# Keys out of PSUM at once, finished in SBUF with a table: five shared banks, heads projected side by side, router with the values

## The chip, the cores and the metric

The kernel runs on all 8 cores of one Trainium2 chip, each with its own 256 of the 2048 query rows, all without exchange. The time is device microseconds of the slowest core.

## The reference, cut to what matters

One transformer block on 2048 tokens of 128 features: 16 heads of 64, and a routed feed-forward part of 8 experts.

```python
xn = _layernorm(x)
q, k, v = split(xn @ w_qkv.T)                       # 16 heads of 64
fenc = fourier @ w_fproj.T + b_fproj                # [2048, 64], the same for every head
q = q * cos + rotate_half(q) * sin + fenc
k = k * cos + rotate_half(k) * sin + fenc
attn = softmax(q @ k.T * 64 ** -0.5)
attn_out = (attn @ v) @ w_out.T + b_out
logits = xn @ w_router.T                            # 8 experts, the best 2 of each token
hidden = silu(xn @ w_gate.T)
y = sum(combine[:, e:e + 1] * (hidden @ w_down[e].T) for e in range(8))
return x + attn_out + y
```

`fenc` depends on the position alone. `logits` are needed for all 2048 tokens on each core, since an expert's capacity counts the tokens before.

## The kernel before, in words

**Work.** Heads go in 8 pairs (`PAIRS`). The keys of one pair lie as 128 rows (two heads of 64) by 2048 columns and are made in 4 chunks of 512. Scores have keys as rows and the core's 256 queries as columns. A turn is two blocks of 128 keys for both heads; a pair has 8 turns, the kernel 64. In each turn PE makes the scores (`S`, 16 matmuls: high and low parts of keys and queries, and the row maximum subtracted through a `share` matmul), ScalarE (ACT) takes the exponentials (L601), and at each even turn PE multiplies the two turns before with the values (`O`, into `oT`). GpSimd (POOL) adds the probabilities up for the denominator (`add_up`, L301, 128x1024, seven a pair) and adds the two halves at a pair's end (`fold`, L307). For the last pair VectorE (DVE) does both.

**Ahead of a pair's scores** stand: the keys (`kk`: three matmuls into one of two banks `k_bank`; on DVE times the swapped sine table into `k_sin`, L823, and times cosine back into the same bank, L824), a DMA that swaps the rows of `k_sin` into `k_turn`, the waves (`kf` on PE: `fenc` of this chunk by one matmul onto the same bank), the turned half added on DVE (L831), the high part cast on ACT (`kh`, L666) and the low part on DVE (`kl`, L837), which frees the bank. Then the row maximum of this pair's scores: 16 matmuls (`mx`) of 512 columns, each reduced by DVE (L848), `mneg`, and `mq`, the maximum turned to columns by small matmuls. The queries (`qp` on PE, two products on DVE, two sums and the low part on POOL), and the values for two pairs at a time (`v`, 8 fills of two blocks, copied by ACT).

**Banks.** Of the eight PSUM banks the scores have two, `oT` one, `k_bank` two. The other three are the `ring`: each fill (`mx`, `v`, `qp`, `mq`, `den`, `pj`, `lg`, `ct`, `ex`, `hd`) takes the next of the three, and waits until its last content was read.

**After a pair:** `den` (sums over rows, by matmuls with `ones`), its reciprocal on DVE, and `pj`: the projection with `wo`, one head after the other, each added to `acc` by DVE (L892).

**Experts.** The router's logits are fills `lg` 0 to 3 at turns 51, 53, 55, 55, each of 12 matmuls with 8 columns. From turn 56 on DVE ranks the experts (`lt`, `rank`), PE counts places (`ct`), and four fills `ex` do the down projection at turns 59 and 61.

**Order.** All engines go through one list `EVENTS` and take what is theirs. It is made of `START` (written out by hand, up to the first scores) and `make_plan`, in which each event of a pair has a turn relative to the pair's first, as `KEYS_AT` for `kk`. Every engine is in order, so a wait of one event stops all behind it on that engine. All DMAs are on the queue of SyncE (SP).

## Time and profile before

| | us |
|---|---|
| median of 3 runs (lowest, highest) | 314.27 (313.27, 315.62) |
| the profiled execution | 314.43 |
| its span on the slowest core (core 1) | 312.6 |
| spans of all cores | 307.5 to 312.6 |
| granted TensorE clock, mean by core | 0.948 to 0.969 of full |
| busy: PE, DVE, POOL, ACT | 281.4, 205.6, 157.9, 129.7 |

The span runs from the first to the last instruction, so some 1.8 us of the execution lie around it. Busy times of different engines overlap. Times in the trace count from the span's start; the first scores (turn 0) begin at 49.66 us.

### The profile page before, as it was taken

How to read it: one execution, taken by the hardware profiler on the slowest of the kernel's cores; microseconds unless marked ns; L12 is line 12 of the kernel's file. 1: busy time of each engine (PE TensorE's matmuls, PEld its weight loads, DVE VectorE, ACT ScalarE, POOL GpSimd, SP SyncE). 2: the span in 40 equal slices, each digit the busy share in tenths (PEclk: the TensorE clock that was granted, in tenths of full speed). 3: DMA queues.
4: the chain of work that ended last, by engine and by line, in shares of the span. 5: the costliest groups of instructions: out<-in, count | busy, mean ns of one | idle time of the engine just before them, and what ended most of it. 6: DMA issues, size and time to landing. Idle time of an engine off the chain costs nothing.

```text
span 312.6 us, 6403 instructions; the slowest of 8 cores (307.5 to 312.6 us)
## 1 busy us (share of the span) xinstructions
PE 281.4 (90%) x2494; PEld 209.2 (67%) x2494; DVE 205.6 (66%) x421; ACT 129.7 (41%) x202; POOL 157.9 (50%) x101
## 2 busy tenths in 40 slices
PE   7577987799898999999999999999999999997994
PEld 7454555567676767776777677767676777864653
DVE  1854655667667886788678677766876676067582
ACT  1457342325353444354534553364435334231211
POOL 0242202356747685778568856885697657400000
PEclk9978999699999999999999999999999999697899
DMA  6992002501224121112111311131111110000000
GB/s 119 300 283 107 0 1 61 142 17 36 59 60 156 34 63 35 36 34 61 34 36 36 77 32 30 43 77 31 30 45 34 35 29 8 2 0 2 0 2 18
DMA packets 10573, 17.21 MB, mean 55 GB/s; under 512 B 2630, under 2 KB 4264, under 8 KB 10288
## 3 DMA queue, kind: packets, MB, share of 16 engines
q1 hardware_dynamic: 10544, 16.81, 20.5%
q8 instruction: 20, 0.33, 0.5%
q14 instruction: 9, 0.07, 0.1%
HBM read 9.33 MB, written 0.13 MB: 30 GB/s over the span
## 4 chain that ended last, share of the span: by engine, by line
PE 71%; DVE 9%; ACT 6%; DMA 4%; POOL 3%; issue 3%; SPq 1%; DVEq 0%; ACTq 0%
PE ring L383 22%; PE scores_at L383 21%; PE oT L383 17%; PE k_bank L383 11%; DMA probs<-in_x 3%; DVE mparts L848 3%; POOL sums L301 2%; ACT probs L601 2%; DVE acc L892 1%; ACT v L689 1%; ACT probs L639 1%; DMA k_turn<-k_sin 1%; SPq L314 1%; DVE cos L751 1%; DVE k_bank L831 1%
## 5 line engine op out<-in xcount | busy, mean ns | idle before, releaser
L301 POOL TENSOR_TENSOR sums<-sums,probs 128x1024 f32<-128x1024 f32 x42 | 100.2, 2387 | 37.8 <-ACT probs L601 37.1
L848 DVE TENSOR_REDUCE mparts<-ring 128x1 f32<-128x512 f32 x128 | 82.4, 685 | 52.4 <-PE ring L383 51.1
L601 ACT ACTIVATE probs<-scores_at 128x1024 f32<-128x1024 f32 x64 | 65.8, 1027 | 77.5 <-PE scores_at L383 75.5
L383 PE MATMUL oT<-probs,v 128*64 128x256 f32 x512 | 64.1, 393 | 0.0
L383 PEld LDWEIGHTS oT<-probs,v 128*64 128x64 f32 x512 | 34.6, 140 | 22.0 <-issue 8.1
L383 PE MATMUL scores_at<-qh,kh 64*128 64x256 f32 x256 | 43.5, 337 | 3.5 <-ACT probs L601 3.5
L383 PEld LDWEIGHTS scores_at<-qh,kh 64*128 64x128 f32 x256 | 24.8, 190 | 18.4 <-issue 9.9
L383 PE MATMUL ring<-kh,qh 64*128 64x512 f32 x128 | 28.4, 438 | 9.6 <-DVE acc L892 4.0
L383 PE MATMUL scores_at<-ql,kh 64*128 64x256 f32 x256 | 36.8, 284 | 0.0
L383 PE MATMUL scores_at<-mq,share 64*128 64x256 f32 x256 | 36.8, 284 | 0.0
L383 PE MATMUL scores_at<-qh,kl 64*128 64x256 f32 x256 | 36.7, 283 | 0.0
L666 ACT CAST kh<-k_bank 128x512 fp32r<-128x512 f32 x32 | 18.8, 587 | 40.7 <-DVE k_bank L831 38.2
L301 POOL TENSOR_TENSOR sums<-probs 128x1024 f32<-128x1024 f32 x7 | 16.7, 2385 | 21.4 <-ACT probs L601 21.4
L383 PEld LDWEIGHTS scores_at<-ql,kh 64*128 64x128 f32 x256 | 25.2, 193 | 0.1
L383 PEld LDWEIGHTS scores_at<-qh,kl 64*128 64x128 f32 x256 | 25.0, 192 | 0.0
L383 PEld LDWEIGHTS scores_at<-mq,share 64*128 64x128 f32 x256 | 25.0, 191 | 0.0
L831 DVE TENSOR_TENSOR k_bank<-k_bank,k_turn 128x512 f32<-128x512 f32 x28 | 19.4, 692 | 7.3 <-DMA k_turn<-k_sin 4.7
L383 PEld LDWEIGHTS ring<-kh,qh 64*128 64x128 f32 x128 | 12.5, 185 | 17.1 <-issue 6.2
L824 DVE TENSOR_TENSOR k_bank<-k_bank,cos 128x512 f32<-128x512 f32 x32 | 22.0, 689 | 0.8 <-PE k_bank L383 0.8
L689 ACT COPY v<-ring 128x512 f32<-128x512 f32 x32 | 18.6, 588 | 8.9 <-PE ring L383 8.8
L921 POOL TENSOR_TENSOR wl<-w_raw,wh 128x384 fp32r<-128x384 f32 (+1 forms) x8 | 8.6, 1070 | 22.0 <-ACT wh L628 22.0
L383 PE MATMUL ring<-wvh,xh 128*128 128x256 f32 x64 | 19.5, 305 | 0.0
(136 smaller groups left out, 453.3 us busy)
## 6 DMA issues: line engine op xcount, KB each, us to landing
k_turn<-k_sin SPq DMA_DIRECT2D x112, 64.0 KB, 2.1
w_raw<-in_w SPq DMA_DIRECT2D x6, 192.0 KB, 2.6
probs<-in_x SPq DMA_DIRECT2D x4, 256.0 KB, 7.1
cos<-in_cos SPq DMA_DIRECT2D x4, 256.0 KB, 7.6
sin<-in_sin SPq DMA_DIRECT2D x4, 256.0 KB, 9.1
swapped<-in_swapped SPq DMA_DIRECT2D x1, 1024.0 KB, 12.7
wd<-in_wd SPq DMA_DIRECT2D x1, 1024.0 KB, 5.3
probs<-in_four SPq DMA_DIRECT2D x4, 196.0 KB
```

The lines of the kernel that those rows point to most:

```text
L301: eng.tensor_tensor(to, to if n > 1 else old, new, ALU.add).then_inc(summed, 1)
L314: sp.dma_start(dst, src).then_inc(s, 16)
L383: return pe.matmul(o, l, r, start=start, stop=stop, skip_group_check=True)
L601: act.activation(probs[:, t % SLOTS, :, :, :].rearrange("p a b c -> p (a b c)"), scores_at[:, :, :].rearrange("p a b -> p (a b)"), ACT.Exp ...
L639: ins = act.activation(x[:, b, :], x[:, b, :], ACT.Identity, scale=stats[:, 2, b:b + 1], bias=stats[:, 3, b:b + 1])
L666: act.copy(kh[p % 2][:, CHUNK * c:CHUNK * (c + 1)], k_banks[n % 2][:, :]).then_inc(k_high_done, 1)
L689: act.copy(v[g % 2][:, V_BLOCKS * s:V_BLOCKS * (s + 1), :], to[:, :]).then_inc(emptied["act"], 1)
L751: ins = dve.tensor_tensor(beats[:, :, e, some], gates[:, :, some], this, op)
L824: dve.tensor_tensor(k, k, cos[:, at], ALU.mult).then_inc(k_roped, 1)
L831: dve.tensor_tensor(k, k, k_turns[n % 2][:, :], ALU.add).then_inc(k_summed, 1)
L848: dve.tensor_reduce(mparts[:, OWN_BLOCKS * h + i_q, c:c + 1], to[:, :], AX.X, ALU.max).then_inc(emptied["dve"], 1)
L921: pool.tensor_tensor(wl[p % 2][:, some], w_raw[:, some], wh[p % 2][:, some].bitcast(F32), ALU.subtract).then_inc(wl_done, 1)
```

## The change

1. **Keys.** `kk` of pairs 1 to 7 is now `kp`, a fill like the others: DVE reads it twice, into `k_sin` (L892) and into one of three SBUF tensors `k_cos` (L895), and the bank is free. POOL adds the table `fenc` (`kw`, L996), DVE adds the turned half (`ka`, L902), ACT casts the high part from `k_cos`, DVE makes the low part (`kl`, L908). The waves matmul goes for these pairs.
2. **Table.** `fe` was one fill of the core's own 256 columns. It is now four of 512, at `START`, turn 0 and twice turn 1.
3. **Five shared places.** When pair 0's keys are done, the two `k_bank` join the ring; `make_places` says which bank each fill has and whose reading it waits for.
4. **Projection.** Both heads of `pj` are issued alternately, each into its own bank. `mq` has two matmuls over all 128 rows from `mwide`, which ACT makes by two copies (`me`).
5. **Router.** Its 8 columns are joined to the last value group, which has one block in a fill (16 fills of 264 columns, each read by two ACT copies). `lg` goes, as do its DMA and its high and low part.
6. **Who does what.** `fold` of all pairs and `wl` of pairs 2 to 7 go from POOL to DVE; the last pair's adds, but for one, from DVE to POOL.
7. **Order.** Keys two turns earlier, maxima one earlier, exp table load and casts of the queries later, the last `wd` load later, `START` rewritten.

```diff
-KEYS_AT, FIRST_KEYS_AT = (-11, -9, -7, -5), (-9, -8, -7, -5)
-WAVES_AT, FIRST_WAVES_AT = (-9, -7, -5, -3), (-8, -7, -5, -3)
-LEFT_AT, FIRST_LEFT_AT = (-8, -6, -4, -2), (-7, -6, -4, -2)
+KEYS_AT, FIRST_KEYS_AT = (-13, -11, -9, -7), (-9, -8, -7, -6)
+WAVES_AT, FIRST_WAVES_AT = (-12, -10, -8, -6), (-8, -7, -6, -5)
+TURNED_AT, FIRST_TURNED_AT = (-10, -8, -6, -4), (-7, -6, -4, -3)
+LEFT_AT, FIRST_LEFT_AT = (-9, -7, -5, -3), (-6, -5, -3, -2)
...
+def make_places():
+
+    slot, before, free = {}, {}, [(n, None) for n in range(RING_SLOTS)]
+    for ev in EVENTS:
+        if ev in (("kn", 0, CHUNKS - 2), ("kn", 0, CHUNKS - 1)):
+            free.append((RING_SLOTS + ev[2] % 2, ev))
+        elif in_ring(ev):
+            slot[ev], before[ev] = free.pop(0)
+            free.append((slot[ev], ev))
+    return slot, before
...
+                elif kind == "kp":
+                    _, p, c = ev
+                    w, at = slice(P * K, P * (K + 1)), slice(CHUNK * c, CHUNK * (c + 1))
+                    if c == 0:
+                        pe.wait_ge(wl_done, p + 1)
+                    last = three(to[:, :], wh[p % 2][:, w], wl[p % 2][:, w], xh[:, at], xl[:, at])
...
+                elif kind == "ka":
                     _, p, c = ev
-                    n = CHUNKS * p + c
-                    if p == 0:
-                        act.wait_ge(k_waved, n + 1)
-                    else:
-                        act.wait_ge(k_summed, n + 1 - CHUNKS)
+                    n = CHUNKS * (p - 1) + c
+                    act.wait_ge(k_summed, n + 1)
                     if p >= 2:
                         act.wait_ge(scores_done, TURNS * (p - 2) + 2 * c + 2)
-                    act.copy(kh[p % 2][:, CHUNK * c:CHUNK * (c + 1)], k_banks[n % 2][:, :]).then_inc(k_high_done, 1)
+                    act.copy(kh[p % 2][:, CHUNK * c:CHUNK * (c + 1)], k_coss[n % COSS][:, :]).then_inc(k_high_done, 1)
...
+                elif kind == "kp":
                     _, p, c = ev
...
+                    dve.tensor_tensor(k_sins[n % 2][:, :], to[:, :], swapped[:, at], ALU.mult).then_inc(k_sined, 1)
+                    if n >= COSS:
+                        dve.wait_ge(k_rest_done, n - COSS + 1)
+                    dve.tensor_tensor(k_coss[n % COSS][:, :], to[:, :], cos[:, at], ALU.mult).then_inc(emptied["dve"], 1)
+                elif kind == "ka":
                     _, p, c = ev
-                    n = CHUNKS * p + c
-                    k = k_banks[n % 2][:, :]
-                    dve.wait_ge(k_waved, n + 1)
-                    dve.wait_ge(turn_here[n % 2], 64 * ((n - CHUNKS) // 2 + 1))
+                    n = CHUNKS * (p - 1) + c
+                    k = k_coss[n % COSS][:, :]
+                    dve.wait_ge(k_fenced, n + 1)
+                    dve.wait_ge(turn_here[n % 2], 64 * (n // 2 + 1))
                     dve.tensor_tensor(k, k, k_turns[n % 2][:, :], ALU.add).then_inc(k_summed, 1)
                 elif kind == "kl":
                     _, p, c = ev
...
-                    dve.tensor_tensor(kl[p % 2][:, at], k_banks[n % 2][:, :], kh[p % 2][:, at].bitcast(F32), ALU.subtract).then_inc(k_rest_done, 1)
+                    dve.wait_ge(k_high_done, CHUNKS * p + c + 1)
+                    dve.tensor_tensor(kl[p % 2][:, at], k_coss[n % COSS][:, :], kh[p % 2][:, at].bitcast(F32), ALU.subtract)\
+                       .then_inc(k_rest_done, 1)
...
-                if kind == "S" and ev[1] < TURNS * (PAIRS - 1):
+                if kind == "S" and ev[1] < ALL - 2:
                     add_up(pool, ev[1])
...
+                elif kind == "kw":
+                    _, p, c = ev
+                    n = CHUNKS * (p - 1) + c
+                    k = k_coss[n % COSS][:, :]
+                    if p == 1:
+                        wait_read(pool, ("fe", c))
+                    wait_read(pool, ("kp", p, c))
+                    pool.tensor_tensor(k, k, fenc[:, CHUNK * c:CHUNK * (c + 1)], ALU.add).then_inc(k_fenced, 1)
```

**DVE, from the maxima of turn 32 on.** In the order before (`kl` is the low part, L831 the turned half, `k_sin` and `k_bank` the two products of the next chunk):

```order
L848 TENSOR_REDUCE mparts<-ring 128x1 x2
L837 TENSOR_TENSOR kl<-k_bank,kh 128x512
L848 TENSOR_REDUCE mparts<-ring 128x1 x2
L831 TENSOR_TENSOR k_bank<-k_bank,k_turn 128x512
L823 TENSOR_TENSOR k_sin<-k_bank,swapped 128x512
L824 TENSOR_TENSOR k_bank<-k_bank,cos 128x512
L848 TENSOR_REDUCE mparts<-ring 128x1 x2
L880 RECIPROCAL inverse<-ring 128x4
L837 TENSOR_TENSOR kl<-k_bank,kh 128x512
L892 SCALAR_TENSOR_TENSOR acc<-ring,inverse,acc 128x128 x4
L848 TENSOR_REDUCE mparts<-ring 128x1 x2
```

And now (L902 the turned half, L908 the low part, L892 and L895 the products, L351 the fold):

```order
L920 TENSOR_REDUCE mparts<-k_bank 128x1
L920 TENSOR_REDUCE mparts<-ring 128x1
L902 TENSOR_TENSOR k_cos<-k_cos,k_turn 128x512
L908 TENSOR_TENSOR kl<-k_cos,kh 128x512
L920 TENSOR_REDUCE mparts<-k_bank 128x1
L920 TENSOR_REDUCE mparts<-ring 128x1
L351 TENSOR_TENSOR sums<-sums 128x2x256
L892 TENSOR_TENSOR k_sin<-ring,swapped 128x512
L895 TENSOR_TENSOR k_cos<-ring,cos 128x512
L920 TENSOR_REDUCE mparts<-k_bank 128x1
L920 TENSOR_REDUCE mparts<-ring 128x1
```

The low part stood a turn behind the sum, with maxima between; it follows the sum directly. Both, and the fold, now name two tensors of SBUF as their inputs.

**POOL, one pair.** Before, from the fold (L307) of the pair ahead to the last add (L301) of its own:

```order
L307 TENSOR_TENSOR sums<-sums 128x2x256
L301 TENSOR_TENSOR sums<-probs 128x1024
L301 TENSOR_TENSOR sums<-sums,probs 128x1024 x2
L921 TENSOR_TENSOR wl<-w_raw,wh 128x384
L301 TENSOR_TENSOR sums<-sums,probs 128x1024 x2
L932 TENSOR_TENSOR q_sum<-q_sum,q_turn 128x256
L934 TENSOR_TENSOR q_sum<-q_sum,fenc 128x256
L938 TENSOR_TENSOR ql<-q_sum,qh 128x256
L301 TENSOR_TENSOR sums<-sums,probs 128x1024 x2
```

And now, from the pair's first add on (L340 are the adds, L996 the table):

```order
L340 TENSOR_TENSOR sums<-probs 128x1024
L996 TENSOR_TENSOR k_cos<-k_cos,fenc 128x512
L340 TENSOR_TENSOR sums<-sums,probs 128x1024 x2
L1007 TENSOR_TENSOR q_sum<-q_sum,q_turn 128x256
L1009 TENSOR_TENSOR q_sum<-q_sum,fenc 128x256
L996 TENSOR_TENSOR k_cos<-k_cos,fenc 128x512
L340 TENSOR_TENSOR sums<-sums,probs 128x1024 x2
L1013 TENSOR_TENSOR ql<-q_sum,qh 128x256
L996 TENSOR_TENSOR k_cos<-k_cos,fenc 128x512
L340 TENSOR_TENSOR sums<-sums,probs 128x1024 x2
L996 TENSOR_TENSOR k_cos<-k_cos,fenc 128x512
L340 TENSOR_TENSOR sums<-probs 128x1024
```

A table addition now stands ahead of every second add; the fold and the weights are gone.

**ACT, from the exponentials of turn 32 on.** Before, and then now (`probs` are the exponentials, `kh` the high part of the keys):

```order
L601 ACTIVATE probs<-scores_at 128x1024
L698 COPY o_raw<-oT 128x256
L601 ACTIVATE probs<-scores_at 128x1024
L666 CAST kh<-k_bank 128x512
L689 COPY v<-ring 128x512
L601 ACTIVATE probs<-scores_at 128x1024 x2
L666 CAST kh<-k_bank 128x512
```

```order
L654 ACTIVATE probs<-scores_at 128x1024
L762 COPY o_raw<-oT 128x256
L718 CAST kh<-k_cos 128x512
L654 ACTIVATE probs<-scores_at 128x1024
L750 COPY v<-ring 128x512
L654 ACTIVATE probs<-scores_at 128x1024
L684 CAST wh<-w_raw 128x384
L718 CAST kh<-k_cos 128x512
```

In both the cast of the high part stands between two exponentials. It stood behind those of the odd turn, and stands behind those of the even one.

## Rows read from the trace of the kernel before

**Rows 1.** The page: the span, and busy time by engine.

```profile
span 312.6 us, 6403 instructions; the slowest of 8 cores (307.5 to 312.6 us)
...
PE 281.4 (90%) x2494; PEld 209.2 (67%) x2494; DVE 205.6 (66%) x421; ACT 129.7 (41%) x202; POOL 157.9 (50%) x101
```

**Rows 2.** Windows: from:to us, length, busy (instructions) of PE, PEld, DVE, ACT, POOL, clock.

```profile
49.66:62.16 12.50, 8.67 (x57) 6.79 (x56) 6.43 (x11) 4.01 (x6) 4.53 (x4) 0.78 0.46 122
...
49.66:84.50 34.84, 28.81 (x239) 22.05 (x240) 20.20 (x34) 13.46 (x20) 18.61 (x13) 0.90 0.28 71
...
204.72:235.00 30.28, 28.95 (x287) 21.86 (x288) 22.42 (x41) 14.31 (x22) 21.98 (x14) 1.00 0.18 43
...
235.00:264.05 29.05, 28.03 (x283) 21.22 (x285) 20.23 (x36) 11.94 (x17) 19.29 (x9) 1.00 0.12 29
...
264.05:270.15 6.10, 5.38 (x50) 5.00 (x47) 1.46 (x3) 1.58 (x3) 4.63 (x3) 0.84 0.01 3
...
270.15:303.26 33.11, 30.92 (x231) 19.88 (x230) 20.92 (x59) 8.43 (x11) 0.00 (x0) 0.82 0.00 0
```

**Rows 3.** Timeline of PE in a steady pair: start, length, instruction, idle before.

```profile
153.12 0.49 PE L383 MATMUL k_bank<-four,wf 98*128 98x512 f32 x1
...
153.45 0.40 PE L383 MATMUL k_bank<-xh,wh 128*128 128x512 f32 x1
...
159.67 0.71 PE L383 MATMUL ring<-wo,o_raw 64*128 64x128 f32 x8
...
160.97 0.50 PE L383 MATMUL ring<-kh,qh 64*128 64x512 f32 x2 [0.59 <-DVE acc L892]
```

**Rows 4.** Instruction groups of POOL and DVE by shape: busy, mean ns, idle.

```profile
L301 POOL TENSOR_TENSOR sums<-sums,probs 128x1024 f32<-128x1024 f32 x42 | 100.2, 2387 | 37.8 <-ACT probs L601 37.1
...
L307 POOL TENSOR_TENSOR sums<-sums 128x512 f32<-128x512 f32 x7 | 8.9, 1275 | 0.5
...
L921 POOL TENSOR_TENSOR wl<-w_raw,wh 128x384 fp32r<-128x384 f32 x7 | 7.0, 1004 | 13.8 <-ACT wh L628 13.8
...
L831 DVE TENSOR_TENSOR k_bank<-k_bank,k_turn 128x512 f32<-128x512 f32 x28 | 19.4, 692 | 7.3 <-DMA k_turn<-k_sin 4.7 <-PE k_bank L383 2.6
```

**Rows 5.** Timeline of core 0: DVE's L731, and POOL beside it.

```profile
12.19 0.16 DVE L731 SCALAR_TENSOR_TENSOR stats<-mean_var,stats 128x4 f32<-128x4 f32 x1
...
21.89 0.73 POOL L938 TENSOR_TENSOR ql<-q_sum,qh 128x256 fp32r<-128x256 f32 x1 [0.52 <-ACT qh L679]
...
22.13 0.17 DVE L729 RECIPROCAL stats<-stats 128x4 f32<-128x4 f32 x1
...
22.33 0.31 DVE L731 SCALAR_TENSOR_TENSOR stats<-mean_var,stats 128x4 f32<-128x4 f32 x1
```

**Rows 6.** Timelines of core 2, then core 1: DVE's L735, POOL's weights.

```profile
7.19 2.06 DVE L735 TENSOR_SCALAR probs<-probs,mean_var,stats 128x128 f32<-128x128 f32 x4
...
8.53 1.12 DVE L735 TENSOR_SCALAR probs<-probs,mean_var,stats 128x128 f32<-128x128 f32 x4
...
9.37 1.53 POOL L921 TENSOR_TENSOR wl<-w_raw,wh 128x512 fp32r<-128x512 f32 x1 [8.19 <-ACT wh L628]
```

**Rows 7.** Timeline of PE around turns 0 to 2.

```profile
53.55 0.39 PE L383 MATMUL scores_at<-qh,kh 64*128 64x256 f32 x2 [1.56 <-ACT probs L601]
...
57.95 0.80 PE L383 MATMUL k_bank<-xh,wh 128*128 128x512 f32 x1 [1.52 <-DVE kl L837]
```

**Rows 8.** Timeline of PE from turn 55 on.

```profile
265.89 0.66 PE L383 MATMUL ring<-ident,mneg 128*64 128x128 f32 x8 [0.72 <-DVE mneg L853]
...
269.87 0.35 PE L383 MATMUL ring<-wr_high,xl 128*128 128x8 f32 x1
...
272.15 3.34 PE L383 MATMUL oT<-probs,v 128*64 128x256 f32 x16
...
285.98 3.78 PE L383 MATMUL ring<-wd,hT 128*128 128x512 f32 x4 [0.73 <-DVE acc L892]
...
294.89 5.42 PE L383 MATMUL ring<-wd,hT 128*128 128x512 f32 x12
```

More of the change, by code:

```diff
@@ L115, in make_plan @@
         b = TURNS * p
-        last = p == PAIRS - 1
+        first, last = p == 1, p == PAIRS - 1
         at(cols, b + TURNS, "oc", p)
-        at(cols, b + TURNS - last, "fold", p)
-        at(cols, b + (TURNS if last else DEN_AT), "den", p)
-        at(full, b + WEIGHTS_AT, "wh", p)
-        at(full, b + WEIGHTS_AT, "wl", p)
+        if last:
+            at(full, ALL - 1, "fold", p)
+            at(cols, ALL, "dn")
+            at(cols, ALL, "den", p)
+        else:
+            at(full, b + FOLD_AT, "fold", p)
+            at(cols, b + DEN_AT, "den", p)
         if p >= 2:
-            at(full, b + NEXT_WEIGHTS_AT - TURNS if p > 2 else 0, "wn", p)
-        for s, c, i in FIRST_MAX_AT if p == 1 else MAX_AT:
+            at(full, max(b + NEXT_WEIGHTS_AT, 0), "wn", p)
+            at(rows, b + WEIGHTS_AT, "wh", p)
+            at(cols, b + WEIGHTS_AT, "wl", p)
+        for s, c, i in FIRST_MAX_AT if first else MAX_AT:
             for ev in mx_events(p, c, i):
@@ L279, in wait_read, with wait_free @@
             eng.wait_ge(emptied[r], count)
+        def wait_free(eng, ev):
+            old = BEFORE[ev]
+            if old is not None and old[0] == "kn":
+                eng.wait_ge(k_low_done, old[2] + 1)
+            elif old is not None:
+                wait_read(eng, old)
         def sum_count(t):
@@ L438, in waves, with folded_sums @@
                 return mm(to, wf[0:FROWS, :], four[0:FROWS, at], start=False, stop=False)
+            def folded_sums(p, to, stop):
+                pe.wait_ge(folded, p + 1)
+                for i_q in range(OWN_BLOCKS):
+                    for h in range(2):
+                        last = halves(to[:, 2 * i_q + h:2 * i_q + h + 1], sums[:, p % 2, h, 0, P * i_q:P * (i_q + 1)], ones[:, 0:1],
+                                      start=(i_q == 0 and h == 0), stop=stop)
+                return last
             def fill(ev):
@@ L527, in fill @@
                     p = ev[1]
-                    pe.wait_ge(folded, p + 1)
-                    final = p == PAIRS - 1
-                    for i_q in range(OWN_BLOCKS):
-                        for h in range(2):
-                            last = halves(to[:, 2 * i_q + h:2 * i_q + h + 1], sums[:, p % 2, h, 0, P * i_q:P * (i_q + 1)], ones[:, 0:1],
-                                          start=(i_q == 0 and h == 0), stop=not final)
-                    if final:
-                        pe.wait_ge(exp_done, ALL)
+                    if p < PAIRS - 1:
+                        last = folded_sums(p, to, True)
+                    else:
                         for j in range(TURN):
@@ L995 @@
     }
-    order = ["x", "w", "wv", "wf", "wo", "bo", "wr", "wg", "wd", "cos", "sin", "swapped", "four", "ident", "tri", "earlier"]
+    order = ["x", "w", "wv", "wf", "wo", "bo", "wg", "wd", "cos", "sin", "swapped", "four", "ident", "tri", "earlier"]
     feeds = []
```

269 lines of the change are left out of this document (142 added, 127 removed).

## Prediction

> **What bounds the kernel now.** I read the page first. The reader sees that PE is busy for 90% of the span and every other engine for at most two thirds [rows 1]. Next came the windows by stage, cut where the last scores of each head pair begin [rows 2]. A turn is two blocks of keys, a pair is eight turns. Between 84.5 and 235.0 us five pairs follow each other, 30.0 us each in three of them and 0.3 more in the first and the last, of which the last is shown. In each PE is busy for 29.0 us at full clock, DVE for 22.4 and POOL for 21 to 22. So this half of the span is PE's. Three places are not. Turns 0 to 7 (49.66 to 84.5) take 34.8 us, and in the first 12.5 of them PE works for 8.7 us at a granted clock of 0.78. The step from the last scores of pair 6 to the first of pair 7 (264.05 to 270.15) takes 6.1 us. Turns 56 to 63 take 33.1 us at a granted clock of 0.82 [rows 2].
>
> **What leaves PE.** In a steady pair four waves matmuls go. One starts at 153.12 and the next matmul at 153.45, so each is worth 0.33 us: 1.3 us a pair [rows 3]. The projection of both heads takes eight matmuls in 0.71 us; side by side it can take between half of that and all of it, and I take 0.25 us off. The 0.59 us that PE waited behind it for DVE goes, because five places instead of three stand ready [rows 3]. The maximum as 4 wide passes instead of 8 half ones I put at nothing; what the eight take bounds it, and comes with turn 55 below. The rest of PE's work, 29.0 - 1.3 - 0.25 = 27.4 us, would be the new period if nothing else took over.
>
> **What DVE and POOL get.** POOL gets four table additions of 128x512. The fold has that shape and took 1275 ns; POOL loses this fold and the low part of the weights, 1004 ns [rows 4]. By its instructions (seven adds of 2.39, three query ones of 0.73, and those two) it has 21.2 us now, so 21.2 + 5.1 - 2.3 = 24.0 us of 30. DVE gets the two for about 0.7 and 0.5 us (its 512-wide sum takes 0.69), so 22.4 + 1.2 = 23.6 us [rows 2, 4]. Neither number alone reaches 27.4.
>
> But the kind of the DVE instructions changes. The sum with the turned half and the low part of the keys read one operand from PSUM; now both come from SBUF, as for the fold and the weights: ten such instructions a pair. The trace of before shows what such instructions do beside POOL, in small places at its start. On core 0 the L731 instruction, with two small SBUF inputs, takes 0.16 us while POOL is idle, and 0.31 when it begins at 22.33 under a POOL subtraction that ends at 22.62: it ends at 22.64. The one-input reciprocal of 0.17 us in front of it, under the same POOL instruction, shows nothing [rows 5]. On core 2 four one-input scalings in SBUF (L735) take 2.06 us beside POOL's weights, against 1.12 on core 1, and on core 1 it was POOL that came second: 1.53 us, where the fold of the same width takes 1.28 [rows 4, 6]. I read this as one port that is held for most of an instruction.
>
> The Trainium skill says so too: "SBUF — State Buffer", section "Who interferes with whom", has it that a VectorE instruction with two SBUF inputs contends with a GpSimd instruction that reads SBUF, and that the later one waits until the earlier is done. By that rule the trace agrees for L731; without it the steady period would be the 27.4 us above.
>
> The price, by rows: on the port lie POOL's 24.0 us and ten DVE instructions of about 0.55 us, 29.5 us a pair, against 30.0 now. That is the lower end for a pair. For two turns the order gives a loop in which each step waits for the one before: POOL's add of the odd turn 2.4 (DVE reads maxima and new keys meanwhile), the table addition 1.25, DVE's sum 0.55, POOL's add of the even turn 2.4, DVE's low part 0.55: 7.15 us, 28.6 for four. It gains some 1.8 where one turn of eight has no add, and loses about 2.2 for POOL's three query instructions (0.73 us each) and up to 2.4 each for the fold and the weights, which may come upon an add: 28.6 - 1.8 + 2.2 + 1.8 = 30.8 us. ScalarE passes this on: the cast of the high keys stands ahead of the next exponentials in its queue, the scores of the turn after wait for those, and so PE waits. The upper end is 33.5 us, if POOL takes the port whenever both wait (DVE then sits out two adds, 2.4 more in a third to a half of the four loops). I take 30.8: five pairs cost 5 x 0.8 = +4.0 us, from a range of -3 to +17.5. So the 1.3 + 0.6 + 0.25 us that PE saves in a pair become idle time of PE.
>
> **Turns 0 to 7.** PE waited 1.56 us before the second scores, for exponentials that stand behind the cast of the queries, and 1.52 us before the third keys, for a DVE instruction on the first; the third scores began only at 62.1, where the short window ends, 8.5 us after the second [rows 2, 7]. The casts now stand a turn later, and new keys need only one of five places. With both waits and the half clock behind them gone, I put turns 0 to 7 at 34.8 - 5.0. Against that stand three more table matmuls (1.0 us), one chunk of keys more and the same port. Ahead of turn 0 one value fill goes, the maxima find two more places, and two small copies come: I estimate -2. Together -5.5 us, bounds -1 and -9, the 9 being all that PE sat idle and half-clocked in the short window (12.5 - 8.7, and 5 for the clock) and nothing paid back.
>
> **Turns 48 to 55.** Their last new keys come two turns earlier, 24 router matmuls leave (the other 24, below, take 3.6 us, half of it at half clock, so about 2.6), and from turn 53 DVE has only maxima. 29.05 becomes about 26.5: -2.5 us, bounds 0 and -4.
>
> **264.05 to 270.15.** Here the other 24 router matmuls stand between the maximum's last and the last of them, which starts at 269.87: 3.6 us [rows 8]. Their eight columns go along with the values of the last group. The maximum is a turn earlier, so PE's wait of 0.72 us for it goes too. (The eight matmuls of the maximum take 0.66 us here, the bound on what four wide ones save or cost in a pair.) 6.1 becomes 1.9 us: -4.2, bounds -3.3 and -4.5.
>
> **Turns 56 to 63.** The clock had fallen under the router matmuls and was half for turn 56: the values of two turns took 3.34 us, of which half would be 1.7, and the scores, just ahead, lost about 0.9 [rows 8]. It fell again after PE waited for DVE around the places of the experts (the last of these waits was 0.73 us), and the first down projection took 3.78 us where twelve like its four take 5.42 [rows 8]. The first fall should go. The second depends on DVE's routing chain, some 8 us long. It no longer waits for the router, but POOL now makes five of this pair's adds, and the chain's comparisons have two SBUF inputs: each add that comes first costs it up to 2.4 us. I keep the second fall: -2 us, bounds +2 and -6.
>
> **The end** (303.26 on): the projection's 0.25 us and half a microsecond before the last exponentials: -0.7, bounds 0 and -1.5.
>
> **Sum:** -5.5 + 4.0 - 2.5 - 4.2 - 2.0 - 0.7 = -10.9 us. The profiled execution took 314.4 us around its span of 312.6, which is the median of the runs (314.27) within 0.2. 314.4 - 10.9 = 303.5 us.
>
> **Rivals.**
> - *The port hardly matters* for long instructions (evidence against it: rows 5 and 6; for it: that those are all short, none is a 128x1024 add). PE stays the bound at 27.4 to 28 us a pair: 5 x -2.3 instead of +4, and a routing chain without blocks, -3: about 285 us. Chance 0.12.
> - *The port takes over* (slower than before). POOL wins whenever both wait; DVE's sum of the turned keys then sits behind one add and its low part behind another, ScalarE and PE behind that, and PE's gaps bring the half clock into the steady pairs, as at 268 us. A pair of 33.5 us: 5 x 3.5 = +17.5, turns 0 to 7 and what is ahead of them gain only 2.5, turns 48 to 55 nothing, and turns 56 to 63 cost 1: 314.4 + 17.5 - 2.5 - 4.2 + 1 - 0.5 = 325.7 us. It decides from a period of about 32.5 us on, where the gains at both ends are eaten. For it: the port's bound of 29.5 is already next to 30.0, and the order puts sum and low part back to back. Against it: on core 0 DVE's short instruction got in between two of POOL's. Chance 0.18.
> - *A draw*: a pair of about 32.2 us, 5 x 2.2 = +11 instead of +4, with a start that gains only 3 instead of 5.5: 313.0 us. Chance 0.18.
> - *The forecast*, 303.5 us, its own range 295 to 310. Chance 0.52.
>
> **How the numbers follow.** About 1% is what a measurement of this kernel can tell from no change: 311.1 to 317.4 us. Faster holds the forecast and the first rival, 0.64; within 1% is the draw, 0.18; slower is the port's taking over, 0.18. The range leaves out most of the first rival and half of the second, about 0.18 in all: 288 to 324 us.
>
> **What the new profile would show.** Right: L902 and L908 (sum and low part) with mean times well over 0.69 us, ending with POOL's L340; the period between 85 and 235 us near 30 to 31 us with PE busy for 27 to 28 of it; DVE busy much more than 23.6; a granted clock near 1 at the place of the old 268 us; the third scores before 57 us (62.1 now). Wrong: L902 and L908 at 0.69 us and a period near 27.5 us (no port), or a period above 32 us and a granted clock below 0.95 in it (the port and the clock together).

## The result, and the profile after

The changed kernel takes 347.9 us (median of four runs, 347.3 to 348.1) against 314.7 us (313.3 to 315.6): 1.106 times as long, 95% interval 1.101 to 1.110. The profiled execution has a span of 346.1 us on core 1. Forecast were 303.5 us, range 288 to 324. The result lies outside the range and on the other side of no change. Times of runs are medians of fast executions (in some others, whatever the kernel, half of the cores run at a lower clock), so an expectation can quote a slightly higher time of the same run, as 319.5 us for 318.4.

The page of the changed kernel: span, busy time by engine, and the granted clock in 40 slices.

```profile
span 346.1 us, 6272 instructions; the slowest of 8 cores (333.3 to 346.1 us)
...
PE 287.9 (83%) x2389; PEld 214.1 (62%) x2389; DVE 263.0 (76%) x429; ACT 137.1 (40%) x240; POOL 196.0 (57%) x120
...
PEclk9679999997896999688987899899989996997799
```

PE fell from 90% to 83% of the span, although it executes fewer matmuls; DVE has 57 us more, POOL 38. The windows are cut at the same scores as in [rows 2] (the last scores of each pair; columns as there).

```profile
48.92:55.82 6.90, 6.90 (x60) 5.96 (x60) 4.42 (x8) 4.87 (x8) 5.57 (x5) 1.00 0.42 107
48.92:78.82 29.90, 27.66 (x244) 20.71 (x243) 26.44 (x37) 15.63 (x24) 25.63 (x17) 1.00 0.35 90
78.82:118.96 40.14, 33.17 (x280) 25.74 (x279) 31.75 (x46) 14.66 (x22) 24.52 (x15) 0.83 0.13 31
118.96:157.26 38.30, 31.87 (x281) 24.44 (x280) 31.81 (x45) 14.89 (x24) 26.17 (x16) 0.87 0.16 39
157.26:197.60 40.34, 33.55 (x280) 26.01 (x278) 30.91 (x43) 14.55 (x24) 23.78 (x15) 0.83 0.13 32
197.60:232.80 35.20, 30.00 (x280) 22.58 (x278) 30.36 (x41) 15.06 (x31) 22.84 (x14) 0.95 0.13 31
232.80:267.87 35.07, 30.32 (x280) 22.73 (x278) 30.79 (x43) 15.83 (x35) 25.25 (x15) 0.95 0.14 31
267.87:300.72 32.85, 26.45 (x250) 18.75 (x249) 28.19 (x39) 12.78 (x22) 21.86 (x12) 0.90 0.19 55
300.72:303.36 2.64, 1.85 (x22) 1.55 (x21) 1.72 (x1) 1.50 (x4) 1.85 (x2) 1.00 0.00 0
303.36:337.49 34.13, 30.24 (x230) 20.02 (x231) 20.37 (x54) 8.24 (x10) 13.97 (x6) 0.85 0.00 1
```

Against [rows 2], stage by stage: ahead of turn 0 -0.7 us; turns 0 to 7 -4.9 (29.90 against 34.84); the five pairs from 78.82 to 267.87 us 189.1 against 150.5, so **+38.6**; turns 48 to 55 +3.8; the step to pair 7 -3.5; turns 56 to 63 +1.0; the end -0.7. Before rounding the sum is +33.5, the difference of the two spans (346.1 - 312.6). The five pairs alone are more than the whole difference.

Take the pair 118.96 to 157.26, 8.3 us longer than before. PE is idle for 6.4 us where it was for 1.0: +5.4. Its work takes 31.9 us at a granted clock of 0.87; without that fall it is 28.0 (a run below shows it at full clock), so the half-clock stretches behind the gaps cost 3.9. What the change took off PE is 1.0 (29.0 to 28.0). DVE is busy for 31.8 us, where the work counted ahead was 23.6. The two pairs of 35 us have less of both losses: PE is idle for some 5 us, and the granted clock is 0.95. Why they wait less stays open.

The groups of instructions on DVE and POOL, answering to [rows 4] (busy, mean ns | idle):

```profile
L902 DVE TENSOR_TENSOR k_cos<-k_cos,k_turn 128x512 f32<-128x512 f32 x28 | 37.4, 1334 | 0.0
L908 DVE TENSOR_TENSOR kl<-k_cos,kh 128x512 fp32r<-128x512 f32 x28 | 30.4, 1084 | 18.3 <-ACT kh L718 18.3
L351 DVE TENSOR_TENSOR sums<-sums 128x512 f32<-128x512 f32 x8 | 15.9, 1992 | 0.1
L345 DVE TENSOR_TENSOR wl<-w_raw,wh 128x384 fp32r<-128x384 f32 x6 | 14.7, 2449 | 0.2
L892 DVE TENSOR_TENSOR k_sin<-ring,swapped 128x512 f32<-128x512 f32 x18 | 12.3, 682 | 4.1 <-PE ring L428 4.0
...
L340 POOL TENSOR_TENSOR sums<-sums,probs 128x1024 f32<-128x1024 f32 x46 | 114.4, 2487 | 45.1 <-ACT probs L654 43.9
```

L892 is the comparison: the same width, one input from PSUM, 0.68 us. The instructions with both inputs in SBUF take 1.1 to 2.4 us. POOL's adds are hardly longer (2.49 against 2.39 in [rows 4]): it is DVE's short instruction that mostly comes second.

How that reaches PE shows in turns 33 to 35. First DVE, from the fold of pair 3 to the low part of a chunk of keys:

```profile
209.01 2.44 DVE L351 TENSOR_TENSOR sums<-sums 128x512 f32<-128x512 f32 x1
211.38 0.68 DVE L892 TENSOR_TENSOR k_sin<-ring,swapped 128x512 f32<-128x512 f32 x1
...
213.97 2.76 DVE L345 TENSOR_TENSOR wl<-w_raw,wh 128x384 fp32r<-128x384 f32 x1
216.65 0.68 DVE L902 TENSOR_TENSOR k_cos<-k_cos,k_turn 128x512 f32<-128x512 f32 x1
218.01 0.69 DVE L908 TENSOR_TENSOR kl<-k_cos,kh 128x512 fp32r<-128x512 f32 x1 [0.68 <-ACT kh L718]
```

POOL beside it:

```profile
208.51 2.39 POOL L340 TENSOR_TENSOR sums<-probs 128x1024 f32<-128x1024 f32 x1 [3.58 <-ACT probs L654]
212.73 1.28 POOL L996 TENSOR_TENSOR k_cos<-k_cos,fenc 128x512 f32<-128x512 f32 x1 [1.83 <-DVE k_cos L895]
213.97 2.35 POOL L340 TENSOR_TENSOR sums<-sums,probs 128x1024 f32<-128x1024 f32 x1
```

And what ACT and PE do at the end of it:

```profile
217.36 0.62 ACT L718 CAST kh<-k_cos 128x512 fp32r<-128x512 f32 x1 [5.33 <-DVE k_cos L902]
217.88 1.02 ACT L654 ACTIVATE probs<-scores_at 128x1024 f32<-128x1024 f32 x1
```

```profile
218.12 0.47 PE L428 MATMUL ring<-kh,qh 64*128 64x512 f32 x1 [3.20 <-ACT kh L718]
```

The fold begins 0.50 us into an add and ends 0.55 us after it, where it takes 0.68 with nothing in its way (run 2 below): it did next to nothing until the add was over. The low weights begin together with an add and end 0.41 us after it, where run 2 has 0.56. The sum L902 comes behind both in DVE's row. ACT waits 5.33 us for it, with the exponentials behind the cast, although PE had finished their scores 3.4 us before they began, and PE waits 3.20 us. Gaps of 3.2 to 3.7 us stand at this turn, the fourth, of each of pairs 1 to 6 (and one in turn 7).

### The profile page after: what moved, and what is told of

It is laid out like the page before. It is cut to its first block, busy times and chain, and to the rows that moved or that the text cites. A ratio compares the mean times of both kernels' runs of the same rounds, so it can differ in the third digit from the quotient of the medians.

```text
span 346.1 us, 6272 instructions; the slowest of 8 cores (333.3 to 346.1 us)
## 1 busy us (share of the span) xinstructions
PE 287.9 (83%) x2389; PEld 214.1 (62%) x2389; DVE 263.0 (76%) x429; ACT 137.1 (40%) x240; POOL 196.0 (57%) x120
## 4 chain that ended last, share of the span: by engine, by line
PE 43%; DVE 33%; issue 13%; ACT 8%; DMA 2%; DVEq 0%; ACTq 0%
PE ring L428 15%; PE scores_at L428 12%; PE k_bank L428 10%; DVE mparts L920 10%; DVE k_cos L902 9%; PE oT L428 6%; ACT kh L718 4%; DVE sums L351 4%; DVE kl L908 2%; DVE k_sin L892 2%; DVE cos L815 2%; DMA probs<-in_x 2%; DVE k_cos L895 2%; ACT probs L695 1%; ACT xh L669 1%
## 5 line engine op out<-in xcount | busy, mean ns | idle before, releaser
L340 POOL TENSOR_TENSOR sums<-sums,probs 128x1024 f32<-128x1024 f32 x46 | 114.4, 2487 | 45.1 <-ACT probs L654 43.9
L654 ACT ACTIVATE probs<-scores_at 128x1024 f32<-128x1024 f32 x64 | 65.5, 1024 | 54.5 <-PE scores_at L428 54.1
L920 DVE TENSOR_REDUCE mparts<-ring 128x1 f32<-128x512 f32 x78 | 52.1, 683 | 13.6 <-PE ring L428 8.1
L996 POOL TENSOR_TENSOR k_cos<-k_cos,fenc 128x512 f32<-128x512 f32 x28 | 36.9, 1318 | 21.8 <-DVE k_cos L895 21.6
L428 PE MATMUL scores_at<-qh,kh 64*128 64x256 f32 x256 | 45.8, 353 | 1.9 <-ACT probs L654 1.0
L908 DVE TENSOR_TENSOR kl<-k_cos,kh 128x512 fp32r<-128x512 f32 x28 | 30.4, 1084 | 18.3 <-ACT kh L718 18.3
L718 ACT CAST kh<-k_cos 128x512 fp32r<-128x512 f32 x28 | 17.3, 619 | 61.4 <-DVE k_cos L902 61.4
L920 DVE TENSOR_REDUCE mparts<-k_bank 128x1 f32<-128x512 f32 x50 | 34.1, 683 | 8.7 <-PE ring L428 7.0
L428 PE MATMUL scores_at<-ql,kh 64*128 64x256 f32 x256 | 38.3, 294 | 0.0
L902 DVE TENSOR_TENSOR k_cos<-k_cos,k_turn 128x512 f32<-128x512 f32 x28 | 37.4, 1334 | 0.0
L428 PE MATMUL k_bank<-kh,qh 64*128 64x512 f32 x50 | 23.4, 472 | 16.0 <-ACT kh L718 15.9
L340 POOL TENSOR_TENSOR sums<-probs 128x1024 f32<-128x1024 f32 x8 | 19.2, 2395 | 25.4 <-ACT probs L654 25.4
```

Of the source, the lines that this page charges most:

```text
L340: eng.tensor_tensor(to, to if n > 1 else old, new, ALU.add).then_inc(summed, 1)
L428: return pe.matmul(o, l, r, start=start, stop=stop, skip_group_check=True)
L654: act.activation(probs[:, t % SLOTS, :, :, :].rearrange("p a b c -> p (a b c)"), scores_at[:, :, :].rearrange("p a b -> p (a b)"), ACT.Exp ...
L718: act.copy(kh[p % 2][:, CHUNK * c:CHUNK * (c + 1)], k_coss[n % COSS][:, :]).then_inc(k_high_done, 1)
L902: dve.tensor_tensor(k, k, k_turns[n % 2][:, :], ALU.add).then_inc(k_summed, 1)
L908: dve.tensor_tensor(kl[p % 2][:, at], k_coss[n % COSS][:, :], kh[p % 2][:, at].bitcast(F32), ALU.subtract)\
```

## The experiments

Two theories were stated. **Port**: a DVE instruction with two SBUF inputs and a POOL instruction that reads SBUF exclude each other. **Queue**: the loss comes from the longer chain (table addition in POOL's row, cast ahead of exponentials in ACT's row), whatever the port does. Each ratio is to the kernel before, measured along with the run (314.3 to 315.0 us), with its 95% interval. Runs that differ in one edit are compared by their medians.

**1. Fold and weights back on POOL.**

```diff
-                elif kind == "fold":
+                elif kind == "fold" and ev[1] == PAIRS - 1:
                     fold(dve, ev[1])
-                elif kind == "wl" and ev[1] >= 2:
-                    low_weights(dve, ev[1])
```

> The changed kernel with the fold of pairs 0 to 6 and the low part of the weights of pairs 2 to 7 back on POOL. Port theory (a VectorE instruction with two SBUF inputs and a POOL instruction that reads SBUF exclude each other): the two leave DVE's row in front of the sum with the turned half, where they take 2.44 and 2.76 us behind POOL's adds, so the 3 us gap of PE once a pair goes and with it some half clock: 322 to 335 us. Queue theory (the loss comes from the table addition standing in POOL's row between adds, and the cast standing ahead of the next exponentials; no port): POOL gets 2.3 us more a pair in front of the table addition, so no gain or a loss: 346 to 358 us.

330.3 us, ratio to the kernel before 1.048 (1.044 to 1.052): -17.6 us. The queue theory, by which POOL's longer row costs, is refuted for this part.

**2. POOL busy, but not reading.**

```diff
+            idle = four[:, :].bitcast(F32)
+            if t < 3 or t >= ALL - 2:
+                eng.tensor_tensor(to, to if n > 1 else old, new, ALU.add).then_inc(summed, 1)
+            elif n == 1:
+                eng.memset(to, 1.0)
+                eng.wait_ge(summed, sum_count(t) - 1)
+                eng.memset(idle[:, 0:1024], 1.0).then_inc(summed, 1)
+            else:
+                eng.memset(idle, 1.0).then_inc(summed, 1)
```

> The changed kernel with each of POOL's adds of probabilities from turn 3 on replaced by constant fills that only write SBUF and are meant to keep POOL busy for about as long (the denominators are left out, so the output is another). Port theory: L902 and L908 go back to 0.69 us and fold and weights to about 0.7 and 0.5, the pair takes 27.5 to 29 us, the kernel 290 to 308 us. Queue theory: POOL's row is as long as before, the table addition comes as late, the pair stays above 33 us and the kernel at 335 to 350 us.

296.1 us, ratio 0.940 (0.937 to 0.943): -51.8 us. DVE, then POOL, in the run with fills (L910 is the sum, L359 the fold, L353 the weights; L1004 the table addition):

```profile
171.07 1.58 DVE L910 TENSOR_TENSOR k_cos<-k_cos,k_turn 128x512 f32<-128x512 f32 x1
...
182.15 0.68 DVE L359 TENSOR_TENSOR sums<-sums 128x512 f32<-128x512 f32 x1
186.50 0.56 DVE L353 TENSOR_TENSOR wl<-w_raw,wh 128x384 fp32r<-128x384 f32 x1
186.97 0.68 DVE L910 TENSOR_TENSOR k_cos<-k_cos,k_turn 128x512 f32<-128x512 f32 x1
```

```profile
170.82 1.28 POOL L1004 TENSOR_TENSOR k_cos<-k_cos,fenc 128x512 f32<-128x512 f32 x1
...
181.63 0.95 POOL L344 MEMSET sums<- 128x1024 f32 x1 [3.54 <-ACT probs L662]
182.52 0.95 POOL L346 MEMSET four<- 128x1024 f32 x1
...
185.32 1.81 POOL L348 MEMSET four<- 128x2048 f32 x1
```

Fold and weights keep 0.68 and 0.56 us under a fill, and so does the last sum, which begins under one, its 0.68. The sum that begins under the table addition, which reads, ends 0.55 us after it. The table additions are also why the means did not go all the way back to 0.69 us, as the expectation had it:

```profile
L910 DVE TENSOR_TENSOR k_cos<-k_cos,k_turn 128x512 f32<-128x512 f32 x28 | 27.0, 964 | 0.0
L916 DVE TENSOR_TENSOR kl<-k_cos,kh 128x512 fp32r<-128x512 f32 x28 | 22.5, 802 | 18.6 <-ACT kh L726 18.6
```

The Trainium skill, "SBUF — State Buffer", section "Who interferes with whom", says of two SBUF inputs on VectorE that they contend with a GpSimd instruction that reads SBUF and not with one that only writes it; the rows of single instructions above agree on both halves.

The fills took 1.81 us where an add takes 2.39, so POOL also had less to do. The next run takes that away.

**3. The same length, but reading.**

```diff
+            if 3 <= t < ALL - 2 and n > 1:
+                to, new = to[:, 0:768], new[:, 0:768]
```

> The changed kernel with POOL's adds from turn 3 on, but for the first of a pair, cut to 768 of 1024 columns (a quarter of the denominators is left out, so the output is another). They then take about 1.8 us, as long as the constant fills of the run before (1.81 us, 296.1 us in all), but read SBUF. Port theory: the sum and the low part still wait for them: 318 to 338 us. Theory that POOL's shorter row made the gain of the fills: 294 to 300 us.

330.7 us, ratio 1.050 (1.042 to 1.059). The shortened adds took 1.95 us in the mean. At about the same length, adds cost 35 us more than fills. That POOL reads SBUF is what costs, and it is shown; shortening the adds gave 17 of the 51.8 us.

What the fills leave is telling too. A steady pair of that run:

```profile
111.14:141.30 30.16, 27.99 (x281) 21.17 (x280) 24.86 (x43) 14.58 (x24) 20.13 (x16) 1.00 0.18 42
```

Without POOL's reading adds the pair is still 30.2 us, not 27.4: PE works for 28.0 at full clock and waits 2.2. The 27.4 to 28 us a pair of the rival without a port would not have been there even with most of the port free: PE waits 0.6 to 0.9 us three times a pair for the cast of the high part.

**4. The two instructions in the kernel before.** Fold and low weights (pairs 2 to 7) to DVE, nothing else; they stay at the turns where POOL had them.

```diff
-                elif kind == "fold" and ev[1] < PAIRS - 1:
-                    fold(pool, ev[1])
```

> The kernel before with only the fold of pairs 0 to 6 and the low weights of pairs 2 to 7 moved from POOL to DVE. Port theory: wherever they meet an add of POOL they take 1.5 to 3 us instead of 0.6, which pushes DVE's maxima and the keys back: 316 to 328 us. Queue theory: DVE has 7.6 us of idle time in each pair and the two cost 1.2: 313 to 316 us.

315.3 us, ratio 1.002 (0.999 to 1.005). The port theory's number was wrong, and its rows say why:

```profile
L312 DVE TENSOR_TENSOR sums<-sums 128x512 f32<-128x512 f32 x8 | 5.5, 683 | 3.0 <-POOL sums L301 3.0
...
L306 DVE TENSOR_TENSOR wl<-w_raw,wh 128x384 fp32r<-128x384 f32 x6 | 3.3, 558 | 6.4 <-ACT wh L633 6.4
```

Here the fold stands at turn 8, waits for POOL's last add, and POOL has no next one yet. Nothing meets. So it is not the move to DVE that costs but the place, and the next run puts both back there in the changed kernel.

**5. Place alone.**

```diff
-            at(full, b + FOLD_AT, "fold", p)
+            at(cols, b + TURNS, "fold", p)
...
-            at(rows, b + WEIGHTS_AT, "wh", p)
-            at(cols, b + WEIGHTS_AT, "wl", p)
+            at(full, b + WEIGHTS_AT, "wh", p)
+            at(full, b + WEIGHTS_AT, "wl", p)
```

> The changed kernel, fold and low weights still on DVE, but the fold of a pair at the turn behind its last add (where POOL has no add) and the weights one turn later, as they stand in the kernel before. Port theory: what costs is that they meet an add of POOL in their old places; the fold falls from 2.0 to 0.7 us, and the kernel to 328 to 338 us (347.9 now, 330.5 with both on POOL). Theory that DVE's load of 1.2 us a pair costs the time wherever it stands: 345 to 350 us.

The weights went, with the cast `wh` ahead of them, to the end of their turn, and not a turn further, as the expectation says. 331.1 us, ratio 1.053 (1.045 to 1.061), so -16.8 us with fold and weights still on DVE: as much as with both on POOL. The means fell from 1.99 and 2.45 us:

```profile
L351 DVE TENSOR_TENSOR sums<-sums 128x512 f32<-128x512 f32 x8 | 10.8, 1353 | 9.8 <-POOL sums L340 9.8
...
L345 DVE TENSOR_TENSOR wl<-w_raw,wh 128x384 fp32r<-128x384 f32 x6 | 5.7, 946 | 0.2
```

The fold did not fall to the 0.7 us expected, but the kernel's time lies in the range of the port theory.

**6. The last pair's adds.** Back to DVE in the changed kernel, alone and with run 1:

```diff
-                if ev == ("S", ALL - 1):
-                    add_up(dve, ALL - 2)
+                if kind == "S" and ev[1] > TURNS * (PAIRS - 1):
+                    add_up(dve, ev[1] - 1)
```

> The changed kernel (347.9 us) with nothing but the last pair's adds back on DVE. If the costs add up: 11 us less, 336 to 339 us. If the 11 us of the pair of runs before came from elsewhere: 343 to 349 us.

> The changed kernel with fold and low weights back on POOL (330.5 us) and the last pair's adds back on DVE. Port theory: the routing chain at turns 58 to 60 (16.2 us in the changed kernel against 12.7 before) meets no POOL instruction any more and gives 3 to 4 us: 326 to 328 us. Rival: the adds take as long on DVE itself, in front of the chain: 330 to 333 us. The profile is to show what of the steady pairs is left: by the port theory L902 and L908 still above 0.8 us and pairs of 31 to 34 us.

337.9 us alone, ratio 1.076 (1.069 to 1.083): -9.9. With fold and weights on POOL 318.4 us, 1.012 (1.003 to 1.021): -11.9 against run 1, where 3 to 4 were expected. The last pair of the second, from the first scores of turn 56 to those of 63, in the windows' columns:

```profile
282.10:308.09 25.99, 25.54 (x230) 16.96 (x230) 20.37 (x57) 8.24 (x10) 3.36 (x2) 1.00 0.01 1
```

26.0 us against 34.1 in the changed kernel and 33.1 before [rows 2]. In the changed kernel the comparisons of the ranking stood under two adds: DVE, POOL, and the wait on PE that followed.

```profile
308.05 6.56 DVE L815 TENSOR_TENSOR cos<-gates 128x128 f32<-128x128 f32 x15
314.64 0.69 DVE L351 TENSOR_TENSOR sums<-sums 128x512 f32<-128x512 f32 x1
```

```profile
308.74 2.40 POOL L340 TENSOR_TENSOR sums<-probs 128x1024 f32<-128x1024 f32 x1 [3.30 <-ACT probs L654]
311.29 2.42 POOL L340 TENSOR_TENSOR sums<-sums,probs 128x1024 f32<-128x1024 f32 x1
```

```profile
315.48 1.02 PE L428 MATMUL ring<-ones,sums 128*64 128x1 f32 x16 [3.58 <-DVE sums L351]
```

The same 15 comparisons take 2.21 us in the kernel before, where no add of POOL runs beside them. The fold of pair 6 stands behind them, and PE waits for that fold; the clock fell behind the wait (0.85 in the window). With the adds on DVE the chain is free, PE waits for 0.45 us in all, and the clock is 1.00.

**7. All of the change but the keys, and less.** The kernel before with the router's columns in the last value group, both heads of the projection side by side, and the last adds on POOL; then the same with those adds on DVE.

```diff
-V_BLOCKS = CHUNK // (GROUP * P)
+LAST_GROUP = PAIRS // GROUP - 1
+V_BLOCKS = (2, 2, 2, 1)
...
-                    w = slice(GROUP * P * g, GROUP * P * (g + 1))
...
+                    wide = GROUP * P + (EXPERTS if g == LAST_GROUP else 0)
```

> The kernel before (keys finished in PSUM with the waves matmul, three shared places, fold and weights on POOL) with the router's columns in the last value group, the projection of both heads side by side, and the last pair's adds but one on POOL. If the loss is in the key path alone (both theories): 306 to 311 us, by 3.5 us of the router step, 0.25 us a pair, and the half clock of turn 56. If the other parts lose as well (the rival: POOL's adds block the routing chain): 314 to 320 us.

> The kernel of the run all_but_keys (318.9 us) with the last pair's adds on DVE again: the kernel before with only the router's columns in the last value group and the projection of both heads side by side. Port theory: the routing chain of turns 59 to 60 falls from 12.7 to about 4.6 us, as it did in the changed kernel when its adds went back, so 308 to 311 us. Rival: the adds cost DVE as much as they cost POOL, so 315 to 319 us.

318.9 us, ratio 1.013 (1.009 to 1.016), and 315.4 us, ratio 1.001 (0.998 to 1.004). The last adds cost 3.5 us here too, less than in the changed kernel. But the expected gain of the rest (308 to 311 us) isn't there: from the exponentials of turn 32 to those of 48 the first takes 66.4 us where the kernel before takes 60.3, and from 48 to 56 27.8 instead of 32.3. As I read it, sixteen value fills of 264 columns instead of eight take the places of a ring of three and give back what the router step gains; that alone was not tried. With five places the same fills cost little: in the fills run the pairs that hold them are 30.2 us long, as the others.

**8. The table without POOL.** In the kernel before, the waves matmul replaced by a DVE addition in PSUM; and the same with router_pj.

```diff
+                        dve.tensor_tensor(k, k, fenc[:, at], ALU.add).then_inc(k_fenced, 1)
```

> The kernel before, with the waves matmul of pairs 1 to 7 replaced by an addition of the same table on DVE, in PSUM in place (one operand from SBUF, so the port is not asked for); POOL gets nothing. PE saves 1.3 us a pair, DVE gets 2.8 and has 25.2 of 30. If PE bounds the steady pairs and only the port was in the way: 28.7 to 29.0 us a pair, 308 to 311 us. If DVE's order takes the bound instead: 314 to 318 us.

> router_pj with the table added by DVE in PSUM instead of the waves matmul: everything the change was after that needs neither the port nor five places. If both gains add up: 1 us below router_pj, 307 to 310 us. If PE's 1.3 us a pair comes free now that the rest fits better: 303 to 306 us.

313.7 us, ratio 0.996 (0.993 to 0.999), and 316.3 us, 1.006 (1.003 to 1.010). PE's four matmuls are worth 0.26 us of a pair (29.74 instead of 30.00), not 1.3; the second pays nothing at all. Neither expected gain came.

**9. Slack for the sum.** From the 318.4 us kernel: the sum a turn earlier, then also the weights two turns earlier.

```diff
-            at(full, b + (TURNED_AT, FIRST_TURNED_AT)[first][c], "ka", p, c)
+            at(full, b + (TURNED_AT, FIRST_TURNED_AT)[first][c] - (not first), "ka", p, c)
+            at(full, b + (TURNED_AT, FIRST_TURNED_AT)[first][c], "kc", p, c)
...
-WEIGHTS_AT, NEXT_WEIGHTS_AT = -14, -20
+WEIGHTS_AT, NEXT_WEIGHTS_AT = -16, -20
```

> fold_wl_on_pool_last_adds_on_dve (319.5 us) with DVE's sum of the turned half one turn earlier for pairs 2 to 7, the cast and all else in their places, so that a sum held up by an add has a turn of slack before ScalarE asks for it. If the loss is handed on through the cast in ScalarE's row (sum late, cast late, exponentials late, PE late): pairs fall from 33.5 to about 31.5 us and the kernel to 308 to 313 us. If the port's mere occupation bounds the pair (POOL 26.3 us and DVE's eight at 0.65, 31.5 us, with gaps that can't be filled): 316 to 320 us.

> sum_a_turn_earlier (315.5 us) with the weights' high and low part two turns earlier. There PE waited 15 us in all for the low weights on POOL, which come behind its adds. If rows and places bound the pairs: the wait goes and the kernel takes 303 to 309 us. If the port's occupation does (26.3 us of POOL and 5.2 of DVE, 31.5 a pair against the 33 to 34 seen): the wait turns up elsewhere, 313 to 317 us.

314.8 us, ratio 1.004 (1.000 to 1.008), and 316.7 us, 1.007 (1.003 to 1.012). A turn of slack gave some 4 us, between the two expectations, and not clear of the noise, as the two intervals overlap; the weights gave nothing. In the second the sum takes 1.81 us in the mean and the low part 1.38. DVE is busy for 28.5 to 30.5 us of pairs of 30.5 to 34.3, POOL for 27 to 29.3 in all but the first, and PE's longest waits, 10 us in all, are now for DVE at the projection. Order moves the loss about; it doesn't remove it.

**10. The table off POOL, the other instructions on the port.** DVE multiplies in place in PSUM and adds the table on the way into SBUF; once in the order of run 9 and once in the change's own.

```diff
+                    chain(dve.tensor_tensor(to[:, :], to[:, :], cos[:, at], ALU.mult))
...
+                    dve.tensor_tensor(k_coss[n % COSS][:, :], to[:, :], fenc[:, at], ALU.add).then_inc(emptied["dve"], 1)
```

> The run above with the table added by DVE on the way out of PSUM (times cosine in place, then plus table into the SBUF tensor: each one SBUF input), and nothing of the keys on POOL. The port carries 21.2 us of POOL and 5.2 of DVE, DVE has about 25 us of work. Port theory: pairs of 28 to 30 us and 295 to 304 us in all, the best of all so far. If DVE becomes the bound: 308 to 313 us.

> fold_wl_on_pool_last_adds_on_dve (319.5 us, the change's own order of the keys) with the table added by DVE on the way out of PSUM. If the port is what makes the pairs 33.5 us: 300 to 308 us even in the old order. If the order is: 314 to 320 us.

318.0 us, ratio 1.013 (1.005 to 1.021), and 326.7 us, 1.039 (1.032 to 1.045): 1 and 8 us worse than with the table on POOL. My expectation was wrong. In the second, sum and low part still took 1.31 and 1.03 us (1.38 and 1.36 with the table on POOL), so what they meet is mostly the adds of 2.39 us; and DVE had 2.8 us more to do in a pair.

**11. POOL stands back.** To the 326.7 us kernel only waits were added, on POOL:

```diff
+                    if lows:
+                        pool.wait_ge(k_rest_done, CHUNKS * (lows[-1][1] - 1) + lows[-1][2] + 1)
...
+                elif kind == "ka":
+                    pool.wait_ge(k_summed, CHUNKS * (ev[1] - 1) + ev[2] + 1)
+                    while held:
+                        add_up(pool, held.pop())
```

> table_from_psum_old_order (326.7 us) with one thing added: in a turn with a sum POOL's add waits until the sum is done, and in the turn after it until the low part is done (this makes POOL idle for some 1.5 us four times a pair and takes nothing away). Port theory: sum and low part fall from 1.31 and 1.03 us to about 0.7, the pairs from 33.5 to 30 to 31 us, the kernel to 306 to 314 us: faster by added waits. If DVE's load or the order of the rows makes the pair: 326 to 332 us, as POOL only gets later.

320.0 us, ratio 1.017 (1.011 to 1.022): 6.7 us faster by added waits, where 13 to 21 were expected. The groups show the half that was missed:

```profile
L911 DVE TENSOR_TENSOR kl<-k_cos,kh 128x512 fp32r<-128x512 f32 x28 | 51.4, 1837 | 17.6 <-ACT kh L720 17.6
L905 DVE TENSOR_TENSOR k_cos<-k_cos,k_turn 128x512 f32<-128x512 f32 x28 | 21.3, 762 | 0.2
```

The sum is free (0.76 us), on the way to the cast and to PE. But the add that was held back now starts as the sum ends, and the low part, 0.7 us later, finds it running in three of a pair's four chunks (1.84 us in the mean, 2.3 each time). One such case, DVE and POOL:

```profile
163.89 0.69 DVE L905 TENSOR_TENSOR k_cos<-k_cos,k_turn 128x512 f32<-128x512 f32 x1
165.27 2.31 DVE L911 TENSOR_TENSOR kl<-k_cos,kh 128x512 fp32r<-128x512 f32 x1 [0.69 <-ACT kh L720]
```

```profile
164.66 2.37 POOL L342 TENSOR_TENSOR sums<-sums,probs 128x1024 f32<-128x1024 f32 x1 [0.85 <-DVE k_cos L905]
```

I had not seen that the two need the port in turn.

**12. A version that beats both.** The kernel before with its router fills earlier, alone and with the table added by DVE:

```diff
-EXPERT_AT = {("gh",): 44, ("gl",): 44, ("lg", 0): 51, ("lg", 1): 53, ("lg", 2): 55, ("lg", 3): 55, ("lt",): 56, ("rank", 0): 56, ("rank", 1): 56,
+EXPERT_AT = {("gh",): 44, ("gl",): 44, ("lg", 0): 49, ("lg", 1): 51, ("lg", 2): 52, ("lg", 3): 53, ("lt",): 56, ("rank", 0): 56, ("rank", 1): 56,
```

> The kernel before with its four router fills at turns 49, 51, 52 and 53 instead of 51, 53, 55 and 55, nothing else. If what the router costs at 264.05 to 270.15 us is that it stands at the last turn, together with the half clock behind its 24 narrow matmuls in a row: 310 to 312.5 us. If PE's work alone counts: 314 to 315 us.

> The kernel before with the table added by DVE in PSUM (313.7 us, ratio 0.996) and the router's fills at turns 49, 51, 52 and 53 (311.9 us, ratio 0.994). If both gains add up: 310 to 311.5 us, ratio 0.988 to 0.991. If not: 312 to 315 us.

311.8 us, ratio 0.994 (0.990 to 0.998), and 311.2 us, ratio 0.991 (0.988 to 0.995). The step to pair 7 takes 3.0 us in the second instead of 6.1, turns 56 to 63 30.8 instead of 33.1, turns 48 to 55 31.5 instead of 29.1. Of the kernels tried that leave nothing out this has the lowest median (its interval and that of the first overlap), 37 us under the changed one, and it touches neither POOL nor the port.

## Why the prediction was wrong, point by point

- **What bounds the kernel** was read rightly: PE in the pairs.
- **The mechanism** was right: two SBUF inputs on DVE against a reading POOL instruction (runs 2 and 3), passed on to PE by the cast ahead of the exponentials (5.33 us on ACT, 3.20 on PE).
- **The failed step is the price of a pair.** It said 30.8 us with 33.5 as the upper end; measured are 40.1, 38.3, 40.3, 35.2 and 35.1. The term is 5 x 0.8 = +4.0, range to +17.5, and it came out at +38.6. Three things were mis-sized in it. (a) Fold and weights were put at "up to 2.4 each" and taken as 1.8 us together. They stand in DVE's row ahead of the sum, at turns where an add runs, take 1.99 and 2.45 us, and their place alone is worth 17 us of the kernel (runs 1 and 5). (b) The half clock was put only into a rival. It came with every gap of 3 us or more: 3.9 of the 8.3 us of the pair worked out above. (c) Sum and low part were taken at 0.55 each, in a loop in which each begins as POOL's instruction ends. They took 1.33 and 1.08 us in the mean over 28 each; with (a) and the last adds out of the way a pair still takes 33.4 to 34.7 us.
- **What leaves PE** was put too high: its work was to fall by 1.3 + 0.25 us and fell by 1.0. With POOL's adds not reading the pair is 30.2 us, not the 27.4 that "would be the new period if nothing else took over".
- **Turns 0 to 7 and what is ahead of them**, -5.5 together (bounds -1 and -9): -4.9 and -0.7, so -5.7. That the sum fits so well is partly luck: -2 had been put ahead of turn 0, and only some -3.5 in the turns. The third scores came at 55.82 us, before 57, as forecast.
- **Turns 48 to 55**, -2.5 (bounds 0 and -4): +3.8, outside. Of 32.85 us PE works for 26.45; in the other 6.4 it waits, as in the pairs.
- **The step to pair 7**, -4.2 (bounds -3.3 and -4.5): -3.5, and the clock there is 1.00. Right.
- **Turns 56 to 63**, -2 (bounds +2 and -6): +1.0. The first fall of the clock went, as forecast. The routing chain lost more to the adds than the "up to 2.4 each" of one or two: 15 comparisons took 6.56 us instead of 2.2, and the whole move cost 9.9 us (run 6).
- **The end**: -0.7, as forecast.
- **The rivals.** "The port takes over" (325.7 us, chance 0.18) is what happened, in kind: pairs over 33 us with the half clock in them. In size it was 22 us short. Its own bound, DVE sitting out a third to a half of the adds, was too mild, since it left fold and weights out. The sign for it was named ahead: a period above 32 us and a clock below 0.95; the clock was 0.83 to 0.87 in three of the five pairs and 0.95 in two.

What stays open: how the 33.4 to 34.7 us of a pair that remain after runs 1 and 6 divide between the port's occupation and the order. A turn of slack gave some 4 us, standing back 6.7 (in the kernel with the table on DVE), and no run had sum and low part both free beside reading adds.
